# A new order of steps and a longer warm-up in a two-layer cross-attention kernel

**Profile.** How to read it: one execution, slowest core, us unless ns; L and a number is a source line. 1 busy time by engine, 2 the same in 40 slices (tenths; PEclk the granted TensorE clock), 3 DMA queues, 4 the chain that set the end, 5 groups by cost and what they waited for, 6 DMA issues and landing times.

```text
span 296.6 us, 7263 instructions; the slowest of 8 cores (290.0 to 296.6 us)
## 1 busy us (share of the span) xinstructions
PE 276.8 (93%) x2842; PEld 245.3 (83%) x2842; DVE 185.4 (63%) x573; ACT 137.7 (46%) x311; POOL 60.4 (20%) x109
## 2 busy tenths in 40 slices
PE   5599899889979999999999999999999999799997
PEld 3499698678969988988999989898988987586875
DVE  2854487862436778866268787843588976118833
ACT  2355443971411276755222576743222268244760
POOL 0808152400076000000075000000490000060000
PEclk9799999999987999999999999999999999999999
DMA  6997765338556010743357102724582003550001
GB/s 165 292 261 184 196 108 179 130 65 231 128 121 178 21 30 6 205 107 87 69 120 178 40 4 63 190 83 110 122 205 55 4 4 74 131 122 11 5 2 41
DMA packets 22052, 32.10 MB, mean 108 GB/s; under 512 B 5596, under 2 KB 17338, under 8 KB 22011
## 3 DMA queue, kind: packets, MB, share of 16 engines
q1 hardware_dynamic: 17442, 22.66, 29.2%
q0 software_dynamic: 3552, 7.83, 12.4%
q10 hardware_dynamic: 1024, 1.15, 1.4%
HBM read 11.93 MB, written 0.57 MB: 42 GB/s over the span
## 4 chain that ended last, share of the span: by engine, by line
PE 79%; DVE 8%; ACT 6%; DMA 3%; issue 3%; DVEq 0%
PE ring_banks L1024 45%; PE outputs_pair L1177 9%; PE ring_banks L1154 8%; PE ring_banks L1138 7%; PE ring_banks L1034 5%; DVE row_max L810 3%; ACT prob L617 3%; DMA ctx_in<-in_ctxT_dram 2%; PE outputs_pair L1138 2%; PE ring_banks L1285 2%; DMA q_st<-max_rows 1%; DVE ctx_lo L773 1%; DVE prob L827 1%; DVE k_lo L780 1%; PE ring_banks L1267 1%
## 5 line engine op out<-in xcount | busy, mean ns | idle before, releaser
L1024 PE MATMUL ring_banks<-w_hi,ctx_hi 128*125 128x320 f32 (+1 forms) x128 | 42.2, 329 | 3.4 <-issue 3.4
L1154 PE MATMUL ring_banks<-q_st,k_st 103*125 103x224 f32 x240 | 42.3, 289 | 1.3 <-ACT mask_rows L695 0.5
L1138 PE MATMUL ring_banks<-k_st,q_st 96*112 96x376 f32 (+1 forms) x130 | 38.1, 358 | 4.6 <-issue 4.0
L1024 PE MATMUL ring_banks<-w_lo,ctx_hi 128*125 128x320 f32 (+1 forms) x128 | 40.4, 315 | 0.0
L1024 PE MATMUL ring_banks<-w_hi,ctx_lo 128*125 128x320 f32 (+1 forms) x128 | 40.1, 314 | 0.0
L1154 PEld LDWEIGHTS ring_banks<-q_st,k_st 103*125 103x125 f32 x240 | 33.8, 187 | 6.6 <-issue 3.4
L827 DVE TENSOR_TENSOR prob<-ring_banks,semT 125x448 f32<-125x448 f32 x60 | 34.3, 619 | 7.5 <-PE ring_banks L1154 6.2
L1177 PE MATMUL outputs_pair<-prob,val 125*17 125x112 f32 x1280 | 37.0, 260 | 0.5 <-ACT prob L617 0.3
L617 ACT ACTIVATE prob<-prob 125x448 f32<-125x448 f32 x60 | 32.7, 579 | 10.3 <-DVE prob L827 10.2
L815 DVE CUSTOM_DVE_ANT_0 ring_banks<-ring_banks,sem_f 112x298 f32<-112x298 f32 x80 | 37.3, 466 | 0.0
L623 ACT ACTIVATE prob<-ring_banks 125x448 f32<-125x448 f32 x60 | 29.4, 546 | 9.6 <-PE ring_banks L1154 9.0
(11 more groups left out here) (145 smaller groups left out, 490.9 us busy)
## 6 DMA issues: line engine op xcount, KB each, us to landing
ctx_in<-in_ctxT_dram SPq DMA_DIRECT2D x4, 752.0 KB, 5.6
k_st<-k_hi POOLq DMA_DIRECT2D x16, 141.0 KB, 3.0
k_st<-k_hi SPq DMA_DIRECT2D x16, 141.0 KB, 2.7
q_st<-q_hi SPq DMA_DIRECT2D x24, 84.0 KB, 2.2
k_st<-k_hi POOLq DMA_DIRECT2D x16, 94.0 KB, 3.2
k_st<-k_hi SPq DMA_DIRECT2D x16, 94.0 KB, 2.5
q_st<-q_hi SPq DMA_DIRECT2D x24, 56.0 KB, 2.0
wq<-in_Wq_dram SPq DMA_DIRECT2D x2, 576.0 KB, 8.0
```

The costliest lines, as they stand in the source:

```text
L1024: last = nc.tensor.matmul(dst, *terms[t], start=(t == 0), stop=(t == n - 1))
L1138: last = nc.tensor.matmul(t[0:S, 0:TP], q_st[place][0:rows, p, r * S:r * S + S], k_st[place][0:rows, p, :], start=True, stop=True)
L1154: last = nc.tensor.matmul(t[0:CT, r * PAIR_W:r * PAIR_W + PAIR_W], k_st[place][0:K_EXP, p, c * CT:c * CT + CT], q_st[place][0:K_EXP, p, :] ...
```

**Old kernel.**

| what | before |
|---|---|
| median of 3 runs | 299.02 us (298.16 to 299.05) |
| span of the profiled execution, slowest core (core 6) | 296.6 us |
| spans of the 8 cores | 290.0 to 296.6 us |
| core 6: mean granted TensorE clock | 0.983 |
| core 0: span, clock | 295.5 us, 0.988 |
| core 2: span, clock | 291.8 us, 1.000 |
| TensorE busy, core 6 | 276.8 us (93%) |
| VectorE, ScalarE, GpSimd busy, core 6 | 185.4, 137.7, 60.4 us |

**Computes.**

```python
def layer0(x, ctx):
    text, ip = ctx[:, :77], ctx[:, 77:]
    q, k, v = x @ Wq, text @ Wk, text @ Wv
    text_out = softmax(q_h @ k_h.T * scale) @ v_h
    scores = q_h @ (ip @ Wk_ip)_h.T * scale
    text_probs = softmax(q @ k.T * scale)          # over all channels
    sem = (text_probs @ text) @ ip.T * scale
    ip_out = softmax(scores + 0.5 * sem) * spatial_mask @ (ip @ Wv_ip)_h
    return (text_out + ip_out) @ Wout + bout + x

def layer1(x, ctx):
    text, ip = ctx[:, :-8], ctx[:, -8:]
    out_text = softmax(q_h @ k_h.T / 4) @ v_h
    out_ip = softmax(q_h @ k_ip_h.T / 4 + box_mask) @ v_ip_h
    return (out_text + out_ip) @ w_out + b_out + x
```

**Change tried.** The list holds the same steps in another order. At the start "warm" stands first, "gram" comes ahead of the first "k", and the stacks, loads and mask rows are issued at other places. Of the order of the steps the diff shows the start, the part from the end of layer 0 to the first maxima of layer 1 of the first sequence, and the end. In "warm" the wait for all zeroed columns stands behind the matmuls and one for the written bank in front of them, and there are thirteen matmuls.

```diff
 ORDER = """
-0.qs.0.0 0.ctx.0.0 0.ctx.0.1 0.weight.0 0.ctx.0.2 0.warm.0 0.weight.1 0.kt.0 0.weight.2 0.k.0.0 0.k.0.1 0.weight.3 0.qs.0.1
-0.k.0.2 0.qs.0.2 0.ks.0.0 0.weight.4 0.q.0 0.v.0.0 0.ks.0.1 0.gram.0 0.v.0.1 0.tp.0 0.begin.v.0.2 0.load.13 0.tpn.0 0.tpT.0
-0.v.0.2 0.ks.0.2 0.sem.0 0.max.0.0 0.qs.0.3 0.max.0.1 0.max.0.8 0.ks.0.3 0.semT.0 0.weight.5 0.begin.k.1.0 0.aux.1 0.load.12
...
-0.exp.0.4.0 0.exp.0.4.1 0.extra 0.ks.1.1 0.exp.0.4.2 0.ipkT.1 0.pv.0.3 0.pv.0.4 1.ctx.0.0 0.oT.0.0 0.oT.0.1 1.ctx.0.1
-0.ks.1.2 0.oT.0.2 1.ctx.0.2 0.ipv.1 1.kt.0 0.hsT.0 0.kip 1.v.0.0 0.out.0 1.q.0 0.xT.1 1.k.0.0 0.q.1 0.ks.1.3 1.k.0.1 1.k.0.2
-1.v.0.1 0.max.1.0 1.tp.0 0.max.1.8 1.tpn.0 1.qs.0.0 1.qs.0.1 1.gram.0 0.max.1.2 0.max.1.10 0.qs.1.0 1.tpT.0 0.qs.1.1
-1.begin.v.0.2 0.max.1.4 1.v.0.2 0.masked 0.max.1.6 0.qs.1.2 1.begin.v.0.3 0.max.1.16 1.sem.0 0.max.1.18 1.v.0.3 0.mT.1.0
-0.max.1.12 0.max.1.14 1.qs.0.2 1.begin.k.1.0 1.k.1.0 0.mT.1.1 1.max.0.0 1.max.0.1 1.begin.k.1.1 1.k.1.1 1.max.0.8 0.exp.1.0.0
-1.max.0.9 0.exp.1.0.1 0.exp.1.0.2 0.exp.1.1.0 1.qs.0.3 1.max.0.2 1.max.0.3 0.exp.1.1.1 0.exp.1.1.2 1.max.0.10 0.pv.1.0
...
-3.oT.1.1 3.oT.1.2 2.out.1 3.hsT.1 2.store.1 3.store.1 3.out.1 2.fill.7.324
+0.warm.0 0.ctx.0.0 0.ctx.0.1 0.qs.0.0 0.qs.0.1 0.weight.0 0.ctx.0.2 0.weight.1 0.weight.2 0.kt.0 0.gram.0 0.qs.0.2 0.k.0.0 0.k.0.1 0.weight.3 0.k.0.2
+0.q.0 0.weight.4 0.v.0.0 0.v.0.1 0.tp.0 0.begin.v.0.2 0.ks.0.0 0.tpn.0 0.tpT.0 0.load.13 0.v.0.2 0.ks.0.1 0.ks.0.3 0.sem.0 0.qs.0.3 0.max.0.0
+0.max.0.1 0.ks.0.2 0.max.0.8 0.begin.k.1.0 0.max.0.9 0.max.0.2 0.begin.v.0.3 0.weight.5 0.semT.0 0.max.0.3 0.max.0.10 0.max.0.11 0.k.1.0 0.load.12
...
+0.exp.0.2.2 0.wo.0 0.residual.0 0.ks.1.0 0.pv.0.1 0.exp.0.3.0 0.exp.0.3.1 0.wq.1 0.exp.0.3.2 0.pv.0.2 0.exp.0.4.0 0.exp.0.4.1 0.exp.0.4.2 0.ks.1.2
+0.pv.0.3 0.extra 1.ctx.0.0 0.ipkT.1 0.mask.1 0.pv.0.4 0.oT.0.0 0.oT.0.1 1.ctx.0.1 1.kt.0 0.oT.0.2 1.ctx.0.2 0.ipv.1 0.ks.1.1 0.hsT.0 1.v.0.0 0.ks.1.3
+0.masked 0.out.0 1.q.0 1.qs.0.1 0.xT.1 1.k.0.0 0.q.1 1.k.0.1 1.k.0.2 1.v.0.1 0.max.1.0 0.max.1.8 1.tp.0 1.qs.0.3 1.gram.0 1.tpn.0 0.max.1.2 0.max.1.10
+1.begin.v.0.2 1.tpT.0 0.max.1.4 0.qs.1.0 1.qs.0.0 1.v.0.2 0.max.1.6 1.sem.0 1.begin.v.0.3 0.qs.1.2 0.max.1.16 0.mT.1.0 0.max.1.18 1.begin.k.1.1
+1.v.0.3 0.max.1.12 1.qs.0.2 0.max.1.14 1.begin.k.1.0 1.k.1.0 0.mT.1.1 1.max.0.0 1.max.0.1 1.k.1.1 1.max.0.8 0.qs.1.1 0.exp.1.0.0 0.exp.1.0.1 1.max.0.9
...
+3.exp.1.2.2 3.pv.1.1 3.exp.1.3.0 3.exp.1.3.1 3.exp.1.3.2 3.pv.1.2 3.exp.1.4.0 3.exp.1.4.1 3.exp.1.4.2 2.hsT.1 3.pv.1.3 3.pv.1.4 3.oT.1.0 3.oT.1.1
+3.oT.1.2 2.out.1 3.hsT.1 3.out.1 2.store.1 2.fill.7.324 3.store.1
 """
...
@@ -338,7 +330,7 @@
                    pv[0][:, :], pv[1][:, :]]
         ZEROED = len(cleared) + 1
         MASK_STEPS = 8
-        WARM = 5
+        WARM = 13
 
         LATE = 5
 
@@ -1218,9 +1210,10 @@
                 if kind == "warm":
 
                     pe.wait_ge(rows_zeroed, 1)
-                    pe.wait_ge(zeroed, ZEROED)
+                    pe.wait_ge(ring_free[SLOTS - 1], 1)
                     for n in range(WARM):
                         nc.tensor.matmul(ps[SLOTS - 1][0:S, 0:KC * S], rowT[:, 0, :], rowT[:, :, :], start=True, stop=True)
+                    pe.wait_ge(zeroed, ZEROED)
                 elif kind == "xT":
                     evacuated(b, "out", 0)
                     if b == B - 1:
```

More of the change, by code:

```diff
@@ L51 @@
 ORDER = """
-0.qs.0.0 0.ctx.0.0 0.ctx.0.1 0.weight.0 0.ctx.0.2 0.warm.0 0.weight.1 0.kt.0 0.weight.2 0.k.0.0 0.k.0.1 0.weight.3 0.qs.0.1
-0.k.0.2 0.qs.0.2 0.ks.0.0 0.weight.4 0.q.0 0.v.0.0 0.ks.0.1 0.gram.0 0.v.0.1 0.tp.0 0.begin.v.0.2 0.load.13 0.tpn.0 0.tpT.0
-0.v.0.2 0.ks.0.2 0.sem.0 0.max.0.0 0.qs.0.3 0.max.0.1 0.max.0.8 0.ks.0.3 0.semT.0 0.weight.5 0.begin.k.1.0 0.aux.1 0.load.12
-0.max.0.9 0.max.0.2 0.begin.v.0.3 0.max.0.3 0.max.0.10 0.max.0.11 0.k.1.0 0.max.0.4 0.begin.k.1.1 0.max.0.5 0.max.0.6 0.v.0.3
@@ L66 @@
[L66 to L95, removed]
@@ L96 @@
-2.exp.1.4.0 2.exp.1.4.1 2.pv.1.3 2.exp.1.4.2 3.max.1.12 3.max.1.14 3.exp.1.0.0 2.pv.1.4 3.exp.1.0.1 2.oT.1.0 3.mT.1.1
-3.exp.1.0.2 2.oT.1.1 3.exp.1.1.0 3.exp.1.1.1 2.oT.1.2 3.exp.1.1.2 3.pv.1.0 3.exp.1.2.0 3.exp.1.2.1 3.exp.1.2.2 3.pv.1.1
-3.exp.1.3.0 3.exp.1.3.1 3.exp.1.3.2 3.pv.1.2 3.qs.1.3 3.exp.1.4.0 3.exp.1.4.1 3.exp.1.4.2 2.hsT.1 3.pv.1.3 3.pv.1.4 3.oT.1.0
-3.oT.1.1 3.oT.1.2 2.out.1 3.hsT.1 2.store.1 3.store.1 3.out.1 2.fill.7.324
+0.warm.0 0.ctx.0.0 0.ctx.0.1 0.qs.0.0 0.qs.0.1 0.weight.0 0.ctx.0.2 0.weight.1 0.weight.2 0.kt.0 0.gram.0 0.qs.0.2 0.k.0.0 0.k.0.1 0.weight.3 0.k.0.2
@@ new lines @@
+0.q.0 0.weight.4 0.v.0.0 0.v.0.1 0.tp.0 0.begin.v.0.2 0.ks.0.0 0.tpn.0 0.tpT.0 0.load.13 0.v.0.2 0.ks.0.1 0.ks.0.3 0.sem.0 0.qs.0.3 0.max.0.0
+0.max.0.1 0.ks.0.2 0.max.0.8 0.begin.k.1.0 0.max.0.9 0.max.0.2 0.begin.v.0.3 0.weight.5 0.semT.0 0.max.0.3 0.max.0.10 0.max.0.11 0.k.1.0 0.load.12
+0.aux.0 0.aux.1 0.max.0.4 0.v.0.3 0.max.0.5 0.max.0.6 0.begin.k.1.1 0.max.0.7 0.max.0.16 0.k.1.1 0.mT.0.0 0.max.0.17 0.begin.v.1.0 0.weight.6
+0.max.0.18 0.begin.v.1.1 0.max.0.19 0.max.0.12 0.v.1.0 0.max.0.13 0.v.1.1 0.ones.0 0.max.0.14 0.load.14 0.ip.1 0.max.0.15 0.exp.0.0.0 0.exp.0.0.1
@@ new lines @@
+0.v.1.2 0.exp.0.0.2 0.load.15 1.next 0.weight.7 0.masks.0 0.mT.0.1 0.ipk.1 0.exp.0.1.0 0.exp.0.1.1 0.pv.0.0 0.exp.0.1.2 0.kip 0.exp.0.2.0 0.exp.0.2.1
+0.exp.0.2.2 0.wo.0 0.residual.0 0.ks.1.0 0.pv.0.1 0.exp.0.3.0 0.exp.0.3.1 0.wq.1 0.exp.0.3.2 0.pv.0.2 0.exp.0.4.0 0.exp.0.4.1 0.exp.0.4.2 0.ks.1.2
+0.pv.0.3 0.extra 1.ctx.0.0 0.ipkT.1 0.mask.1 0.pv.0.4 0.oT.0.0 0.oT.0.1 1.ctx.0.1 1.kt.0 0.oT.0.2 1.ctx.0.2 0.ipv.1 0.ks.1.1 0.hsT.0 1.v.0.0 0.ks.1.3
+0.masked 0.out.0 1.q.0 1.qs.0.1 0.xT.1 1.k.0.0 0.q.1 1.k.0.1 1.k.0.2 1.v.0.1 0.max.1.0 0.max.1.8 1.tp.0 1.qs.0.3 1.gram.0 1.tpn.0 0.max.1.2 0.max.1.10
@@ new lines @@
+1.begin.v.0.2 1.tpT.0 0.max.1.4 0.qs.1.0 1.qs.0.0 1.v.0.2 0.max.1.6 1.sem.0 1.begin.v.0.3 0.qs.1.2 0.max.1.16 0.mT.1.0 0.max.1.18 1.begin.k.1.1
+1.v.0.3 0.max.1.12 1.qs.0.2 0.max.1.14 1.begin.k.1.0 1.k.1.0 0.mT.1.1 1.max.0.0 1.max.0.1 1.k.1.1 1.max.0.8 0.qs.1.1 0.exp.1.0.0 0.exp.1.0.1 1.max.0.9
+0.exp.1.0.2 0.exp.1.1.0 0.exp.1.1.1 1.max.0.2 1.max.0.3 0.pv.1.0 1.max.0.10 0.exp.1.1.2 1.max.0.11 0.exp.1.2.0 1.max.0.4 0.exp.1.2.1 1.max.0.5
+0.exp.1.2.2 0.pv.1.1 1.max.0.6 0.exp.1.3.0 1.max.0.7 1.max.0.16 1.ks.0.1 0.exp.1.3.1 1.semT.0 1.max.0.17 0.exp.1.3.2 2.next 1.mT.0.0 0.pv.1.2
@@ new lines @@
+1.max.0.18 1.max.0.19 1.max.0.12 0.qs.1.3 1.ks.0.0 0.exp.1.4.0 0.exp.1.4.1 1.ks.0.3 1.ks.1.3 0.pv.1.3 1.max.0.13 0.exp.1.4.2 1.max.0.14 1.max.0.15
+1.exp.0.0.0 1.exp.0.0.1 1.masked 1.exp.0.0.2 0.pv.1.4 1.mT.0.1 1.exp.0.1.0 1.v.1.0 1.exp.0.1.1 1.exp.0.1.2 0.oT.1.0 0.oT.1.1 0.oT.1.2 1.exp.0.2.0
+1.pv.0.0 1.pv.0.1 1.ks.0.2 1.exp.0.2.1 2.qs.0.0 1.begin.v.1.1 1.kip 1.exp.0.2.2 1.ks.1.1 1.exp.0.3.0 1.v.1.1 1.exp.0.3.1 0.hsT.1 1.exp.0.3.2 1.ks.1.2
+1.exp.0.4.0 1.pv.0.2 1.exp.0.4.1 1.exp.0.4.2 0.out.1 1.pv.0.3 1.pv.0.4 1.oT.0.0 1.oT.0.1 1.ks.1.0 1.oT.0.2 0.store.1 2.q.0 1.hsT.0 1.residual.0
@@ new lines @@
+1.v.1.2 2.ctx.0.0 2.ctx.0.1 2.ctx.0.2 1.out.0 2.kt.0 1.xT.1 2.k.0.0 1.qs.1.1 1.q.1 2.ks.0.1 1.extra 2.k.0.1 2.k.0.2 2.v.0.0 1.max.1.0 1.max.1.8 2.tp.0
+2.tpn.0 2.gram.0 1.max.1.2 1.max.1.10 2.tpT.0 2.begin.v.0.1 1.max.1.4 2.sem.0 1.max.1.6 1.qs.1.3 1.qs.1.0 2.v.0.1 1.max.1.16 2.begin.v.0.2 2.qs.0.2
+1.max.1.18 2.v.0.2 1.max.1.12 1.qs.1.2 2.qs.0.1 1.mT.1.0 1.max.1.14 2.begin.k.1.0 2.k.1.0 1.mT.1.1 2.max.0.0 2.begin.k.1.1 2.max.0.1 2.qs.0.3
+2.max.0.8 2.k.1.1 2.ks.0.3 2.semT.0 2.max.0.9 2.max.0.2 1.exp.1.0.0 2.max.0.3 2.begin.v.0.3 2.max.0.10 1.exp.1.0.1 2.v.0.3 2.ks.0.0 2.max.0.11
@@ new lines @@
+1.exp.1.0.2 1.exp.1.1.0 2.max.0.4 1.exp.1.1.1 2.max.0.5 2.ks.0.2 1.exp.1.1.2 2.max.0.6 1.pv.1.0 1.exp.1.2.0 2.max.0.7 2.max.0.16 2.kip 1.exp.1.2.1
+1.exp.1.2.2 2.max.0.17 1.exp.1.3.0 2.max.0.18 1.pv.1.1 1.pv.1.2 2.mT.0.0 2.max.0.19 1.exp.1.3.1 2.ks.1.1 2.masked 1.exp.1.3.2 2.max.0.12 2.max.0.13
+1.exp.1.4.0 2.max.0.14 3.next 1.exp.1.4.1 1.exp.1.4.2 2.max.0.15 2.extra 1.pv.1.3 1.pv.1.4 2.exp.0.0.0 2.exp.0.0.1 2.exp.0.0.2 1.oT.1.0 2.mT.0.1
+2.v.1.0 2.exp.0.1.0 1.oT.1.1 2.ks.1.2 2.exp.0.1.1 2.begin.v.1.1 2.exp.0.1.2 1.oT.1.2 2.exp.0.2.0 2.qs.1.3 2.exp.0.2.1 2.ks.1.3 2.pv.0.0 2.pv.0.1
@@ new lines @@
+2.exp.0.2.2 2.exp.0.3.0 2.v.1.1 1.hsT.1 2.exp.0.3.1 2.exp.0.3.2 3.qs.0.1 2.exp.0.4.0 2.pv.0.2 2.exp.0.4.1 2.exp.0.4.2 1.out.1 1.store.1 2.pv.0.3
+2.pv.0.4 2.oT.0.0 2.oT.0.1 2.residual.0 2.v.1.2 2.qs.1.1 2.oT.0.2 3.ctx.0.0 3.q.0 2.hsT.0 3.ctx.0.1 3.kt.0 2.out.0 3.ctx.0.2 2.fill.1.303 2.ks.1.0
+3.qs.0.2 2.xT.1 2.fill.2.304 2.q.1 3.k.0.0 3.qs.0.0 3.k.0.1 2.qs.1.0 3.ks.0.3 3.k.0.2 2.max.1.0 2.max.1.8 3.ks.0.0 3.gram.0 2.max.1.2 2.max.1.10
+3.tp.0 2.max.1.4 3.tpn.0 2.max.1.6 3.v.0.0 2.max.1.16 3.tpT.0 2.max.1.18 3.begin.v.0.1 2.qs.1.2 2.max.1.12 2.mT.1.0 3.sem.0 3.residual.0 3.qs.0.3
@@ new lines @@
+2.max.1.14 3.v.0.1 2.mT.1.1 3.max.0.0 3.max.0.1 3.max.0.8 3.begin.k.1.0 3.ks.0.2 3.max.0.9 3.max.0.2 3.max.0.3 3.k.1.0 3.max.0.10 3.max.0.11
```

(10 more changed lines are left out.)

**Outcome.** The kernel now needs 4.0% more time.

| what | before | after |
|---|---|---|
| median of 4 runs | 298.59 us (298.13 to 299.05) | 312.15 us (308.40 to 315.25) |
| ratio, 95% interval | | 1.0401 (1.0332 to 1.0471) |
| span of the profiled execution | 296.6 us (core 6) | 306.6 us (core 7) |
| spans of the 8 cores | 290.0 to 296.6 us | 301.0 to 306.6 us |
| granted clock (share of full speed), lowest and highest core | 0.983 to 1.000 | 0.967 to 0.983 |

The kernel became 4.0% slower, and every core did. (The median counts one run in which one die ran at a lower clock; the ratio leaves it out.) On the slowest core TensorE is busy 3.1 us longer and idle 6.9 us longer (26.7 against 19.8 us). The warm-up alone is busy 4.7 us longer (10.08 against 5.35 us), so all other work is busy 1.6 us less.

A forecast was written before the change was run, and what follows sets the result against it. TensorE was taken to bound nearly the whole run (busy 276.8 of 296.6 us). Start (1.5 us) and first maximum of layer 1 made 4.6 to 6 us on this core; 3.7 of 299.0 us was booked: 295.3 us, range 292.0 to 299.2.

The forecast's parts named there:

- The middle is saturated (little to gain): Between the start and first-maximum stretches and the tail: TensorE is saturated, so little to gain; no amount booked.
- The start: Start of the run: earlier, longer warm-up bridges TensorE's 3.08 us idle; first product at full clock, about 1.5 us saved.
- The first maximum of layer 1: Its 2.20 us wait: mask rows issued before the query stacks save 1.1 us idle and 2 to 3.4 us clock loss.
- The tail keeps its order: End of the run: the order of steps stays as before; no gain or loss booked.
- A slower kernel: Whole kernel: the outcome that the change makes it slower, chance 0.12, against faster 0.76 and same 0.12.

**Why the prediction was wrong.**

It forecast 295.3 us (292.0 to 299.2) and a gain; 312.15 us and a loss of 4.0% came.

**The main cause** of the loss is the new order in which transfers are issued, not the new order of the products. With the old products and warm-up, but SyncE and GpSimd on the new list and one weight split moved as in the changed kernel, the time was 312.8 us (ratio 1.0436). With the new products and warm-up and nine steps of the list moved, eight of them mere issues of transfers and one a split of a weight on ScalarE, it was 299.25 us (ratio 0.9976). On its slowest core the changed kernel's TensorE waited 17.7 us for stacked queries, keys and row maxima, before 4.4 us.

**"The middle is saturated (little to gain)" was the step that failed.** The prediction put at nothing all that lies between its two stretches, the start and the first maximum of layer 1, and all from there to the tail. There, on the slowest core, came waits of 4.12, 2.11, 1.89, 2.59 and 2.17 us, together 12.9 us, at scores for which the kernel before waited 0.4 us at most. TensorE's high share of busy time showed that each transfer had landed in time; it says nothing of how much later one may land. Three ways in which time was lost were seen:

- A blocked queue. SyncE reached a query stack of sequence 2, whose projection was not there until 137 us, and held three ready key stacks of sequence 1 behind it; they went out from 139.65 us, against 121.17 us with the steps moved. ScalarE waited 5.63 us to write over the keys that were being stacked, the next queries left it 4 us later, and TensorE waited 2.11 us at 154 us instead of 0.76. A wait of 1.89 us at 161 us went with the same run; its path was not followed.
- A small, urgent transfer behind a large one. The row maxima, 3.5 KB each, were issued 1.8 us after a load of 752 KB; TensorE could use them 6.2 us after their issue and waited 2.59 us. With the load issued behind them no wait of 0.3 us was left there.
- Two transfers that meet. A weight split placed earlier let GpSimd's broadcast of auxiliary rows go at 34.55 us instead of 38.92, in the middle of the last query stack, whose low half then needed 6.8 us to land: a wait of 4.12 us. With that split alone put back the low halves landed in 2.3 us and the wait went on all 8 cores; the kernel took 309.5 us, 2.6 us less, though the two intervals overlap. So the low half of a stack issued by SyncE needed 4.5 us longer to land where GpSimd's broadcast was issued into that stack.

What each of the nine moved steps is worth by itself is open.

**The start (1.5 us saved) was right in mechanism and wrong as a gain.** TensorE began at 1.46 us, the 26 passes took 9.0 to 10.6 us on the cores of the two kernels that have them profiled, and the first product ran at full clock on all of these cores (1.00 from 10.4 to 16 us); on most of them the gap ahead of it was gone or under 0.5 us. On core 7 of the changed kernel the passes ran as estimated: 0.56 us apart up to 6.05 us, 0.28 us apart from 6.57 us on, the last ending at 11.54 us. But with the warm-up alone changed the ratio was 1.0006 (0.9965 to 1.0047). The prediction had said that later weights may take "a little" back. On the slowest core of that run new waits for row maxima (1.81 us, and behind it the clock at 0.57 from 123.5 to 127.5 us) and at the first scores of the last layer (1.35 against 0.37 us) came; where the time went on the other cores is open.

**The first maximum of layer 1 (1.1 us of idle and 2 to 3.4 us of clock saved)** improved about as said on the slowest core: with the mask rows issued at 78.86 instead of 82.22 us, no wait there was over 1.26 us where it was 2.13 (the 2.20 us of the prediction are the length of its window, not the wait), and no clock drop followed: 1.00 in every 2 us from 92 to 100 us, where the kernel before had 0.50 from 88 to 92 us. The gain was given back elsewhere: the wait of 4.12 us at 42 us dropped the clock to 0.67 over the next 7.6 us, 2.5 us lost, and from 60 to 70 us it stood at 0.83, 1.7 us more, so that the slowest core's mean clock is 0.983 in both kernels. TensorE idles from 38.28 us, the clock is 0.50 from 41.0 to 42.4 us, and it is still 0.50 from 43 to 47 us, while TensorE is busy without a pause. Averaged over the 8 cores the clock went from 0.993 to 0.977.

**"The tail keeps its order"** did not hold for the transfers. At the first scores of the last layer TensorE waited 1.3 to 1.9 us on all 8 cores, where the slowest core before waited 0.37 us and no core 1.0. This wait stayed with the nine steps moved, so it is not part of what they gave back.

**A slower kernel** was given a chance of 0.12. There were five new or longer gaps of 1.9 to 4.1 us. The diff was read for the places where the old profile had a wait, and not for those where it had none.

**What to carry to other kernels.**

When a list that orders several engines is laid anew, write out each engine's own order, the issuing queues above all, and ask of each entry what it waits for and what ready work stands behind it. A place without a wait in the old profile is no proof of slack: look at how long before its use each transfer lands. An issuing queue has to be laid anew with the products: with SyncE alone put back on the old list under the new products the kernel still lost 3.3%, with a wait of 4.12 us at a place where neither list had one before. And a long list can be right but for a few entries: nine of its 577 steps, moved, took the whole loss away.

**What the runs showed of the hardware.**

- The issue of a transfer can itself become long: SyncE's issue of one weight load took 4.34 us in the changed kernel, where the same load took 0.58 us in the kernel before. It holds what stands behind: with SyncE on the old list two issues took 5.12 us from 35.37 us, and the next went out at 40.53. What makes an issue long was not found. The broadcast of auxiliary rows had been issued just before in both cases, but with all transfers of the new list (core 7) the issue of a load 0.5 us behind it took 0.57 us, and the kernel before has a pair of issues of 3.62 us at 27.36 us, without a broadcast.
- The broadcast writes only 102.8 KB twice, yet needed 6.3 us to land in the changed kernel and 5.9 us in the kernel before, longer than a 752 KB load of a context takes there (5.6 us in the median). Its size in bytes doesn't tell how long it takes.
- The granted clock reads 1.00 from the first microsecond to 11.54 us in the changed kernel, but equal passes of the warm-up do not take equal time. In the changed kernel the weight loads of the first passes start 0.56 us apart, up to 6.05 us, and the 16 from 6.57 us on take 4.42 us, 0.28 us each: half as long. In the kernel before, whose warm-up ends at 8.75 us, they stay 0.56 us apart up to 7.98 us. Until its first change the row of the granted clock did not tell the two levels apart; the length of equal passes did.
